# Column sums on GpSimd, a residual as a product with the identity, and late sums split over two engines, between two graph layers

**Trace summary.** One profiled execution on the slowest core, in us unless ns is written; L12 is line 12 of the kernel. 1 busy time (PEld: TensorE's weight loads), 2 busy tenths in 40 slices (PEclk: granted clock), 3 DMA queues, 4 the chain that ended last, 5 costly groups with the idle time before them and its releaser, 6 DMA issues. The chain is left out here.

```text
span 633.7 us, 10334 instructions; the slowest of 8 cores (627.3 to 633.7 us)
## 1 busy us (share of the span) xinstructions
PE 577.8 (91%) x3854; PEld 214.6 (34%) x3854; DVE 527.6 (83%) x684; ACT 319.1 (50%) x541; POOL 283.5 (45%) x184
## 2 busy tenths in 40 slices
PE   2999999889997979999898999888899999999975
PEld 2662223223333223333223333356333333323311
DVE  4549898988999797778797668775999999999994
ACT  2546877566764647763747655514993201201201
POOL 1304556757767867758677658841000200200201
PEclk9999999989999898999799999989999999999999
DMA  7531342123220104120003000321340001011011
GB/s 216 153 100 35 100 136 79 38 70 101 70 71 32 30 23 123 37 69 2 5 2 101 5 3 18 96 77 34 87 115 2 2 18 51 1 34 35 1 34 34
DMA packets 34682, 35.46 MB, mean 56 GB/s; under 512 B 8888, under 2 KB 25144, under 8 KB 34632
## 3 DMA queue, kind: packets, MB, share of 16 engines
q1 hardware_dynamic: 34632, 34.79, 19.5%
HBM read 29.82 MB, written 4.23 MB: 54 GB/s over the span
## 5 line engine op out<-in xcount | busy, mean ns | idle before, releaser
L1079 POOL TENSOR_TENSOR pair_sum<-ex 128x1024 f32<-128x1024 f32 x63 | 152.6, 2423 | 130.8 <-ACT ex L918 130.8
L685 DVE SCALAR_TENSOR_TENSOR ex<-ps_s,mask_log 128x1024 f32<-128x1024 f32 x128 | 154.6, 1216 | 42.2 <-PE ps_s L434 42.2
L918 ACT ACTIVATE ex<-ex 128x1024 f32<-128x1024 f32 x128 | 135.4, 1058 | 88.7 <-DVE ex L685 88.2
L434 PE MATMUL ps_s<-qT,kT 64*128 64x512 f32 x512 | 146.5, 643 | 21.2 <-DVE ex L685 20.9
L443 PE MATMUL ps_n<-ex,vt 128*32 128x512 f32 x1024 | 127.3, 616 | 0.0
L1285 PE MATMUL ps_n<-pr,hT 128*32 128x512 f32 x1024 | 122.4, 594 | 1.7 <-DVE pr L1364 1.0
L1364 DVE SCALAR_TENSOR_TENSOR pr<-rho,tau,m 128x1024 f32<-128x1024 f32 x96 | 120.8, 1325 | 0.0
L1547 POOL TENSOR_TENSOR fill<-whall,einv 128x512 f32<-128x512 f32 x8 | 13.7, 1728 | 168.7 <-DVE einv L1388 168.7
L434 PEld LDWEIGHTS ps_s<-qT,kT 64*128 64x128 f32 x512 | 51.2, 190 | 88.1 <-DVE ex L685 48.1
L1298 PE MATMUL ps_d<-pr,vrep 128*32 128x512 f32 x480 | 62.3, 593 | 4.5 <-DVE pr L1364 4.5
L1092 POOL TENSOR_TENSOR ctx<-ctx,num 128x512 f32<-128x512 f32 x44 | 60.3, 1370 | 0.3
(11 more groups left out here) (167 smaller groups left out, 548.4 us busy)
## 6 DMA issues: line engine op xcount, KB each, us to landing
adjt<-in_adjT SPq DMA_DIRECT2D x32, 512.0 KB, 3.9
ex<-in_x SPq DMA_DIRECT2D x4, 512.0 KB, 9.5
kT<-s_er SPq DMA_DIRECT2D x1, 2048.0 KB, 10.2
rho<-s_er SPq DMA_DIRECT2D x2, 1024.0 KB, 10.0
xo<-s_x SPq DMA_DIRECT2D x4, 512.0 KB, 8.9
out<-eb SPq DMA_DIRECT2D x8, 256.0 KB, 2.4
xin<-in_x SPq DMA_DIRECT2D x3, 512.0 KB, 4.6
s_x<-y SPq DMA_DIRECT2D x3, 512.0 KB, 3.2
```

The source lines that it names most:

```text
L434: mm = pe.matmul(ps_s[:, t, h, :], kT[half(h), it % 2, jt * P:(jt + 1) * P], qT[half(h), it % 2, :], start=True, stop=True)
L685: dve.scalar_tensor_tensor(out=ex[:, g % EXS, t, :, :], in0=ps_s[:, t, :, :], scalar=-LIM, in1=mask_log[:, it // KC % 2, c * TPC + t, :].u ...
L918: nc.scalar.activation(e, e, ACT.Exp).then_inc(probs, 1)
L1079: nc.gpsimd.tensor_tensor(pair_sum[:, g % PSS], ex[:, g % EXS, 0], ex[:, g % EXS, 1], ALU.add).then_inc(summed, 1)
```

**Starting point.**

- time, median of 3 runs: 635.97 us (635.97 to 636.04)
- the profiled execution's own time: 635.79 us
- its span, slowest core (core 4): 633.7 us
- spans of the 8 cores: 627.3 to 633.7 us
- mean granted TensorE clock of the 8 cores: 0.975 to 0.990
- busy: TensorE, VectorE, ScalarE, GpSimd: 91%, 83%, 50%, 45%
- the passage between the layers, in this trace: about 410 to 444 us

**Reference program.**

```python
h = relu(layernorm(x))
# layer 0
scores = clip(q k^T / sqrt(64), -10, 10); scores = where(mask == 0, -10, scores)
attn = softmax(scores)                       # within each chunk of 256 keys
out = (sum over chunks of attn @ v) @ Wo.T + bo + h
x = x + layernorm(out) * gamma + beta
# layer 1
h2 = relu(layernorm(x));  Wh = h2 @ W        # W: 4 heads x 256 x 64
e = leaky_relu(Wh a1 + (Wh a2)^T); e = where(adj > 0, e, -9e15)
x = x + elu(softmax(e) @ Wh)
```

**Patch.** Four things. The column sums no longer come from 16 products with ones: GpSimd adds the 16 tiles of values elementwise (seven of the fifteen sums in the last two passes, the others in the passage) into a part of the buffer of the adjacency that is free by then, and one product with ones sums that over partitions at the end. The residual of the last block is no longer added by VectorE: products of the identity with it start the accumulation in the four banks that the projection goes on with, and statistics and centring read the banks. The sums of the last pass's chunks 4 and 5 move from VectorE to GpSimd; VectorE adds 6 and 7 to each other and then to the context. The order in the passage changes with it: TensorE turns a tile, makes identity products and a projection ahead of the first late broadcast (and 8 instead of 16 filling transposes before that), and VectorE takes the second half's statistics ahead of the first half's last step.

```diff
--- before.py
+++ after.py
@@ -67,19 +67,6 @@

     for _ in range(count):
         pe.transpose(bank[:, 0:P], held.ident[:, :], held.ident[:, :])
-
-
-def sum_values(pe, held, tiles):
-
-    for jt in tiles:
-        mm = pe.matmul(held.bank[:, 0:F], held.ones[:, :], held.hT[:, jt // TI, jt % TI * F:(jt % TI + 1) * F],
-                       start=(jt == 0), stop=(jt == NT - 1))
-    return mm
-
-
-
-
-


 NIT0 = NI * KC
@@ -148,6 +135,7 @@


     sel_rows = adjt[:, :, :, :].rearrange("p s t i -> p (s t i)")[:, 0:HC * P].bitcast(F32).rearrange("p (c e) -> p c e", c=HC)
+    wh_sum = adjt[:, :, :, :].rearrange("p s t i -> p (s t i)")[:, HC * P:HC * P + F].bitcast(F32)
     sel_in = num[0:SEL_ROWS, 4, :].rearrange("p (b e) -> p b e", e=P)
     ex_flat = ex[:, :, :, :, :].rearrange("p r t h i -> p (r t h i)")
     xt = ex_flat[:, 0:NT * F].rearrange("p (t f) -> p t f", f=F)
@@ -470,18 +458,22 @@
                                        start=(p == 0), stop=(p == KC - 1))
                 mm.then_inc(y_proj, 1)

+            def start_y(t):
+
+                if t == 0:
+                    pe.wait_ge(turn_saved, 2 * (NI - 2) + 1)
+                elif t == 1:
+                    pe.wait_ge(hb_made, NI)
+                pe.matmul(bank[t][:, 0:F], ident[:, :], hb_of(NI - 1)[:, t, :], start=True, stop=False)
+
             def last_y(p):

                 pe.wait_ge(added, (2 * NI - 1) * (NC - 1))
                 if p:
-                    pe.wait_ge(late, NC // 2)
-                else:
-
-                    pe.wait_ge(wh_saved, 2 * (TI * (NI - 2) + 1))
-                    pe.wait_ge(turn_saved, 2 * (NI - 2) + 1)
+                    pe.wait_ge(late, 2)
                 for t in range(TI):
                     mm = pe.matmul(bank[t][:, 0:F], ctx_of(2 * (NI - 1) + p)[:, t * P:(t + 1) * P], woT[:, p, :],
-                                   start=(p == 0), stop=(p == KC - 1))
+                                   start=False, stop=(p == KC - 1))
                     if p == KC - 1 and t % 2:
                         mm.then_inc(y_proj, 1)

@@ -597,46 +589,43 @@

             n = NI - 2
             pe.wait_ge(scaled, (NIT0 - 1) * NC + 1)
-            keep_busy(pe, held, ps_r, 16)
+            keep_busy(pe, held, ps_r, 8)
+            pe.wait_ge(scaled, (NIT0 - 1) * NC + HC)
+            turn_h2(n, 0, bank[0])
+            start_y(1)
+            start_y(3)
+            project_wh(n, 0, bank[2])
             last_broadcast(HC)
             last_broadcast(HC + 1)
-            pe.wait_ge(scaled, (NIT0 - 1) * NC + HC)
-            turn_h2(n, 0, bank[0])
+            project_wh(n, 1, ps_d)
+            start_y(0)
             last_broadcast(HC + 2)
-            project_wh(n, 0, bank[2])
+            pe.wait_ge(wh_saved, 2 * (TI * (NI - 2) + 1))
+            start_y(2)
             last_broadcast(HC + 3)
-            project_wh(n, 1, ps_d)

             last_y(0)
             last_y(1)

-            pe.wait_ge(ones_set, 1)
-            pe.wait_ge(wh_saved, 2 * (TI * n + 2))
-            sum_values(pe, held, range(0, TI))
             pe.wait_ge(*emptied(side_uses[-1]))
             turn_h2(n, 1, ps_p)
-            sum_values(pe, held, range(TI, 2 * TI))
             pe.wait_ge(scaled, NIT0 * NC)
             for t in (2, 3):
                 project_wh(n, t, tail_banks[t % 2])
-            pe.wait_ge(wh_saved, 2 * (NT - TI))
-            sum_values(pe, held, range(2 * TI, NT - TI - 2))
             n = NI - 1
-            pe.wait_ge(y_made, 2 * n + 1)
+            pe.wait_ge(centred, 2)
             turn_h2(n, 0, bank[0])
             turn_er(n - 1, ps_p)
-            pe.wait_ge(y_made, 2 * n + 2)
+            pe.wait_ge(centred, 4)
             for t in (0, 1):
                 project_wh(n, t, bank[2 + t])
-            sum_values(pe, held, range(NT - TI - 2, NT - TI))
             turn_h2(n, 1, bank[1])
-            pe.wait_ge(wh_saved, 2 * (NT - 2))
-            sum_values(pe, held, range(NT - TI, NT - 2))
             for t in (2, 3):
                 project_wh(n, t, bank[t - 2])
             pe.wait_ge(er_saved, n)
             turn_er(n, ps_p)
-            sum_values(pe, held, range(NT - 2, NT)).then_inc(values_summed, 1)
+            pe.wait_ge(values_summed, NT - 1)
+            pe.matmul(ps_d[:, 0:F], held.ones[:, :], wh_sum, start=True, stop=True)

         @block.vector
         def _(dve):
@@ -710,9 +699,7 @@

                 dve.wait_ge(y_proj, 2 * n + hv + 1)
                 dve.wait_ge(hb_made, n + 1)
-                if n == NI - 1:
-                    pass
-                elif n:
+                if n:

                     dve.wait_ge(wh_proj, TI * n)
                     dve.wait_ge(x1_out, 16 * n)
@@ -724,11 +711,12 @@
             def statistics(i, n, hv):

                 done, o = 2 * n + hv, i * TI + hv * 2
-                dve.wait_ge(*((y_made, done + 1) if i == 0 else (x1_made, done + 1)))
+                in_bank = i == 0 and n == NI - 1
+                dve.wait_ge(*((x1_made, done + 1) if i else (y_proj, done + 1) if in_bank else (y_made, done + 1)))
                 if n:
                     dve.wait_ge(l_nb[i], done - 1)
                 for k in range(2):
-                    dve.bn_stats(st[:, o + k, :], y_of(n)[:, hv * 2 + k, :]).then_inc(l_stat[i], 1)
+                    dve.bn_stats(st[:, o + k, :], ps_s[:, hv, k, 0:F] if in_bank else y_of(n)[:, hv * 2 + k, :]).then_inc(l_stat[i], 1)
                 dve.wait_ge(l_stat[i], 2 * done + 2)
                 for k in range(2):
                     dve.bn_aggr(mv[:, o + k, :], st[:, o + k, :]).then_inc(l_aggr[i], 1)
@@ -746,7 +734,7 @@

                 dve.wait_ge(l_var[0], 2 * (2 * n + hv) + 2)
                 for t in (hv * 2, hv * 2 + 1):
-                    dve.scalar_tensor_tensor(out=y_of(n)[:, t, :], in0=y_of(n)[:, t, :], scalar=mv[:, t, 0:1], in1=gamma[:, :],
+                    dve.scalar_tensor_tensor(out=y_of(n)[:, t, :], in0=ps_s[:, hv, t % 2, 0:F], scalar=mv[:, t, 0:1], in1=gamma[:, :],
                                              op0=ALU.add, op1=ALU.mult).then_inc(centred, 1)

             def norm_and_x(n, hv):
@@ -759,12 +747,15 @@
                                                     in1=xin_of(n)[:, t, :], op0=ALU.mult, op1=ALU.add)
                 last.then_inc(x1_made, 1)

-            def add_late(it, c, other):
-
-                dve.wait_ge(scaled, it * NC + c + 1)
-                if c > NC // 2 + 1:
-                    dve.wait_ge(late, c - NC // 2 - 1)
-                dve.tensor_tensor(num_slot(it, c), num_slot(it, c), other, ALU.add).then_inc(late, 1)
+            def add_late():
+
+                last = NIT0 - 1
+                dve.wait_ge(scaled, NIT0 * NC)
+                pair = num_slot(last, NC - 2)
+                dve.tensor_tensor(pair, pair, num_slot(last, NC - 1), ALU.add).then_inc(late, 1)
+                dve.wait_ge(added, last * (NC - 1) + NC - 3)
+                dve.wait_ge(late, 1)
+                dve.tensor_tensor(ctx_of(last), ctx_of(last), pair, ALU.add).then_inc(late, 1)

             def layer1_terms(j, kc):

@@ -851,21 +842,14 @@
             dve.reciprocal(den[:, :], ps_d[:, :]).then_inc(inverted, 1)
             for c in range(HC, NC):
                 scale(last, c, tail_banks[c % len(tail_banks)][:, :])
-                if c > NC // 2:
-                    add_late(last, c, num_slot(last, c - 1))
-
-            dve.wait_ge(added, last * (NC - 1) + NC // 2 - 1)
-            dve.wait_ge(late, NC // 2 - 1)
-            dve.tensor_tensor(ctx_of(last), ctx_of(last), num_slot(last, NC - 1), ALU.add).then_inc(late, 1)
+            add_late()
             add_x(n - 1, 1)
             statistics(1, n - 1, 1)
-            add_residual_h(n, 0, ps_s[:, 0, :, 0:F])
             statistics(0, n, 0)
             centre(n, 0)
-            add_residual_h(n, 1, ps_s[:, 1, :, 0:F])
+            statistics(0, n, 1)
             norm_and_x(n, 0)
             statistics(1, n, 0)
-            statistics(0, n, 1)
             centre(n, 1)
             norm_and_x(n, 1)
             statistics(1, n, 1)
@@ -1091,6 +1075,17 @@
                     pool.wait_ge(added, it * (NC - 1) + c - 1)
                     nc.gpsimd.tensor_tensor(dst, dst, num_slot(it, c), ALU.add).then_inc(added, 1)

+            def sum_wh(t):
+
+                pool.wait_ge(wh_saved, 2 * t + 2)
+                if t == 1:
+                    pool.wait_ge(edged, NI * NC)
+                    pool.wait_ge(m01_made, NI * NC)
+                if t > 1:
+                    pool.wait_ge(values_summed, t - 1)
+                first = wh_sum if t > 1 else wh_of(0, 0)
+                nc.gpsimd.tensor_tensor(wh_sum, first, wh_of(t // TI, t % TI), ALU.add).then_inc(values_summed, 1)
+
             def row(ap, tiles):
                 return ap[:, :].unsqueeze(1).broadcast_to([P, tiles, F])

@@ -1148,6 +1143,8 @@
                     old_it, old_c = divmod(it * NC + c - LAG, NC)
                     if old_it >= 0 and old_c:
```

(20 more changed lines are left out.)

**Estimate beforehand.** The passage between the layers, about 410 to 444 us with VectorE as its long chain, was taken to bound the end; 0.6, 1.4 and 0.3 us, together 2.3, less perhaps 0.2 for sharing, gave 633.9 us, range 632.3 to 636.3.

**Effect.** Change in run time: +2.3%.

The changed kernel takes 650.47 us (median of 4 runs, 648.09 to 653.31) against 635.97 before: a ratio of 1.0232, 95% interval 1.0186 to 1.0278. It is slower by about 14.5 us, far above the forecast range. The profiled execution took 648.09 us, its slowest core 646.0 us. Executions in which several cores of a die ran at a lower granted clock than the others, as happens with either kernel, are left out of the times and ratios here.

A forecast was written before the change was run, and what follows sets the result against it.

The forecast's parts named there:

- The step that failed: Passage's end: GpSimd's last sum after the reduction and the one product with ones should hide behind the exponentials, costing nothing.
- Late sums: Broadcasts and scalings after the reciprocal: TensorE's wait filled, first broadcasts over 1 us faster, last context sum about 0.6 us earlier.
- The residual: VectorE's chain in the passage: two residual sums of 0.68 us each leave it for identity products, saving about 1.4 us.
- Sharing of SBUF: Passage: sums sharing the engines' access to SBUF take back perhaps 0.2 us of the gain.
- Products with ones: Last projection on TensorE: waits behind column sums after its turned tile is saved at 438.02; without them 0.3 us goes.
- The rival named in the forecast: Passage: several VectorE adds lose 1 us each, clock stays low, pair sums held up; about 637.4 us, no separate chance given.

**Why the forecast of a gain was wrong.**

**The main cause.** The changed kernel is slower by 14.5 us because GpSimd now changes between elementwise sums and the reduction over partitions twice on the path, and each change keeps it idle for several microseconds: 5.8 us ahead of the reduction and 6.9 us behind it in the trace of the changed kernel. With the last four tile sums put back to products on TensorE, so that no sum stands beside the reduction, the kernel took 637.89 us instead of 650.47, with eleven sums still on GpSimd. With only the last tile given back to a product, so that no sum stood behind the reduction, it took 643.62 us. Two sums of 128 x 2 elements put around the reduction in the kernel before cost 10 us by themselves (645.75 us). So what counts is the change of kind, not the work. The trace marks each change with two MODIFY_POOL_CONFIG records, which come as soon as the instruction before them has ended, and then GpSimd starts no work for 5.6 to 6.0 us ahead of the reduction and 6.9 to 7.5 us behind it on the eight cores.

In the mean of the cores, the 13.74 us that the passage between the layers lost split so, taken off one after another: 6.74 us by the change behind the reduction, 5.47 us by the one ahead of it, 1.94 us by TensorE's lower clock, and 0.41 us gained by all else. The time went up by 14.5 us, with an interval of about 3 us either way, and the parts of the span on either side of the passage are unchanged within 0.2 us.

**The step that failed.** The forecast put GpSimd's last sum after the reduction, and the one product with ones, at nothing: they were to hide behind the exponentials. The sum itself took 0.71 us, but it started 6.9 us after the reduction, and every engine waited for it before layer 1. The delay that the sums ahead of the reduction cause was not priced at all. The trace of before held the sign: GpSimd's last elementwise instruction ended at 435.56 and the reduction started at 441.81, 0.72 us after its input was ready; where it waited for that input alone, as in the kernel with the last four tiles by products, it started 0.14 us after. On all eight cores of before the reduction started 5.66 to 6.25 us behind that last elementwise instruction. An idle stretch whose named releaser had long ended is one to ask about before work is put into it.

The Trainium skill, "GPSIMD Engine Reference", section 2.1 (Instruction dispatch), says that the first call to a freshly loaded kernel also pays about 6 us of loading, with no instruction visible in the profile, and that one should budget for it. The trace agrees ahead of the reduction: 5.6 to 6.0 us of "issue" in the changed kernel. Behind it, on the way back to a plain sum, the runs show 6.9 to 7.7 us.

**Late sums (forecast: the last context sum 0.6 us sooner).** TensorE's wait for the reciprocal was to be filled, so that its clock rose and the first broadcasts gave back over 1 us, and VectorE was to have two sums fewer between the scalings. The clock rose: it was 1.00 in the stretch, and the first broadcast took 1.02 us instead of 2.04. But this term was too large. In the kernel before, four of the eight cores had that broadcast in 1.10 us already, and their last context sum ended only 0.3 us sooner than on the other four, while VectorE's first late sum, there beside a sum of GpSimd, took 2.37 us instead of 0.86. In the mean of the cores the last scaling ended 9.66 us after the reciprocal's start instead of 10.66. Then VectorE's two sums took 1.52 and 1.03 us instead of 0.69, the first beside GpSimd's context sums, the second beside its column sums: with all column sums as products the second took 0.69 us again and the first still 1.53. The last context sum ended 0.17 us later than before in the mean, after the reciprocal's start, and with all column sums as products 0.17 us sooner.

**The residual (forecast: 1.4 us).** Products with the identity put the residual into the banks, so that VectorE has two sums fewer. The mechanism and the size were right, and the gain was eaten. With all column sums as products on TensorE, the stretch from the last context sum to GpSimd's last root, which the last normalisation needs, took 11.6 us instead of 13.1, 1.5 less. In the changed kernel it took 12.6: the add of the input took 1.21 us instead of 0.68 and the last normalising step 1.35 instead of 0.87 beside GpSimd's column sums.

**Sharing of SBUF (forecast: 0.2 us).** Mis-sized. The four VectorE instructions just named lost about 2.2 us together ((1.52 - 0.69) + (1.03 - 0.69) + (1.21 - 0.68) + (1.35 - 0.87)). Up to GpSimd's last root the column sums on GpSimd cost 1.4 us: it ended 24.98 us after the reciprocal's start with them and 23.62 with all of them as products. The Trainium skill, "GPSIMD Engine Reference", section 1 (Specifications), says that GpSimd shares its way into SBUF with VectorE, with contention for VectorE's instructions that have two SBUF inputs. The trace agrees: a scaling with one input in PSUM kept its 0.69 us while GpSimd added, the adds from SBUF did not.

**Products with ones (forecast: 0.3 us by removing them).** They did delay a projection: without them the last one started 0.05 us after its turned tile was saved instead of 0.34. But they also kept TensorE busy. Without them its granted clock fell to between 0.50 and 0.87 from 424 to 432 us on the eight cores, against 1.00 before, and the projections of the last block's first half ran partly at 1.2 GHz: eight records in 3.66 us instead of 2.02 in the profile of the slowest core. With the last four tiles as products, 40 filling transposes in three lots brought the clock back to 1.00, these projections to 2.02 us, and 1.94 us of the passage with it.

**The rival named in the forecast** (637.4 us by contention, a low clock and late pair sums) pointed the right way for a small part and had the cause of the large one wrong. The contention came; the clock rose where the forecast had feared it low, in the first broadcasts, and fell later, where it had not looked. No delay of pair sums shows: the reciprocal starts at 406.81 us in the mean of the cores, against 406.97.

**What would be left of the change.** Without sums beside the reduction and with the clock at 1.00 the passage is 0.4 us shorter than before, and no gain in time was measured: 636.17 us, ratio 1.002 (1.0003 to 1.0038). With all column sums as products it was 0.5 us shorter, 636.04 us, ratio 1.0002 (0.998 to 1.0023). In the kernel with products the lead of 1.7 us up to the last root ended mostly in TensorE's queue; in the filled one the reduction waited for GpSimd's change of kind, 5.57 to 6.04 us after the last root. The filled kernel measures some 1.2 us over before while its passage is 0.4 us shorter. Most of that lies in the slowest core, which sets the time: over ten runs of each the mean span of the cores was 630.5 us against 630.2, the slowest core's 634.1 against 632.9. What sets the slowest core apart was not settled.

**What to carry to other kernels.**

Before work is put on an engine's idle time, ask what that idle time hides: a stretch of 6 us between two kinds of GpSimd instruction, whose named releaser ended well before or only just before it, may be a cost of its own. Keep GpSimd's reduction over partitions clear of elementwise sums for about 6 us ahead and 7 us behind, or give those sums to another engine. And products that look like ballast may be what holds TensorE's clock for the work on the path behind them: price their removal at the lower clock as well. Read such a clock on every core: one term of the forecast rested on a low clock that half of the cores did not have.

**What the runs showed of the hardware.**

- GpSimd needed 5.5 to 6.3 us from an elementwise instruction to the reduction over partitions where nothing else held it, and 6.9 to 7.7 us from that to the next elementwise one, for sums of 128 x 2 elements (0.2 us) as for 128 x 256 (0.7 us). Two MODIFY_POOL_CONFIG records stand at each such place in the passage, at the end of the instruction before and whether or not the next one's input is ready. What GpSimd does in the gap the trace does not show.
- The granted clock of TensorE differed from core to core for the same program: from 0.51 to 1.00 between 429 and 439 us in the run with four tiles by products, which moved the start of the column maximum from 30.6 to 34.1 us after the reciprocal.
- An add of VectorE from SBUF took 1.5 us instead of 0.69 when a GpSimd add of 128 x 512 ran beside it, and 2.4 us beside one of 128 x 1024; in both cases it ended some 0.5 us after GpSimd's add (at 420.03 behind 419.49, and at 414.18 behind 413.63). A scaling of the same size with one input in PSUM kept its 0.69 us.
